# Fourteen ordering waits of GpSimd on VectorE are left out of a fused layer kernel

### Which function is being tuned?

```python
xn = layernorm(x)
# mixer: 64 states, a scan along the 512 tokens
dA = exp(A * softplus(xn @ Wd.T + bd))
dB = (dA - 1) / (A + 1e-6) * (xn @ WB.T + bB)
Ct = shifted(cumprod(dA, axis=1))            # starts at 1
Y  = (Ct * (Ct * cumsum(dB / (Ct + 1e-6), axis=1))) @ Wo.T + bo
# experts: comb[t, e] is 0 for all but 4 experts of a token
comb = 2.5 * normalized(top4(sigmoid(xn @ gate_w.T) by score + gate_b))
F  = sum_e comb[:, e] * ((silu(xn @ gate_e.T) * (xn @ up_e.T)) @ down_e.T) + shared(xn)
out = x + Y + F
```

### Which lines change?

The list of pairs is emptied, so `wait_port` returns at once for every GpSimd operation. All orders and all other semaphores stay.

```diff
 PORT_FIRST = """
-norm0:wl1 wl4:norm2 wl2:wl6 wl8:wl6 low2:h3 h5:h4 cteps0:low6 h7:low6 h11:tail0 h16:low14 cteps1:db1 low19:db1
-low25:low24 low31:low30"""
+"""
```

### What does the profiler show before the change?

How to read it: one execution, slowest core, us unless ns; L and a number is a source line. 1 busy time by engine, 2 the same in 40 slices (tenths; PEclk the granted TensorE clock), 3 DMA queues, 4 the chain that set the end, 5 groups by cost and what they waited for, 6 DMA issues and landing times. The chain is left out here.

```text
span 104.4 us, 1685 instructions
## 1 busy us (share of the span) xinstructions
PE 92.2 (88%) x425; PEld 68.1 (65%) x425; DVE 93.1 (89%) x265; ACT 72.0 (69%) x128; POOL 55.3 (53%) x67
## 2 busy tenths in 40 slices
PE   5959897879994997869999999999999999999960
PEld 2325765746673874557886888777688787878950
DVE  0657999999978999999999999999999898999980
ACT  3165999969988899958424985499982456876400
POOL 6275397464800446019925400890899708967700
PEclk9999999999999999999999999999999999999999
DMA  2899930001289799990001692899995000020013
GB/s 65 214 341 416 419 132 3 0 0 31 90 241 234 214 243 231 243 228 16 3 0 31 192 207 79 242 232 276 239 234 137 6 0 0 0 100 3 0 71 130
DMA packets 5689, 14.46 MB, mean 139 GB/s; under 512 B 1072, under 2 KB 1712, under 8 KB 5552
## 3 DMA queue, kind: packets, MB, share of 16 engines
q1 hardware_dynamic: 5392, 14.29, 49.7%
q10 hardware_dynamic: 288, 0.08, 0.3%
HBM read 13.05 MB, written 1.31 MB: 138 GB/s over the span
## 5 line engine op out<-in xcount | busy, mean ns | idle before, releaser
L401 POOL TENSOR_TENSOR hl<-h,hh 128x512 fp32r<-128x512 f32 x17 | 21.6, 1296 | 12.2 <-ACT hh L728 6.5
L720 ACT ACTIVATE silu<-gate 128x512 f32<-128x512 f32 x32 | 18.6, 591 | 8.3 <-DVE h L448 5.3
L728 ACT ACTIVATE hh<-h 128x512 fp32r<-128x512 f32 x32 | 19.8, 628 | 6.1 <-DVE h L449 1.7
L952 PE MATMUL gate<-xh,wh 128*128 128x512 f32 (+1 forms) x37 | 15.1, 408 | 0.4 <-ACT silu L720 0.4
L952 PE MATMUL y<-hh,wh 128*128 128x512 f32 (+1 forms) x36 | 13.9, 385 | 1.7 <-DVE hl L401 1.4
L658 ACT ACT_TABLE_LOAD x11 | 14.1, 1283 | 1.8 <-PEq L1097 1.6
L953 PE MATMUL gate<-xh,wl 128*128 128x512 f32 (+1 forms) x37 | 14.4, 389 | 0.0
L957 PE MATMUL gate<-xl,wh 128*128 128x512 f32 (+1 forms) x37 | 14.4, 389 | 0.0
L952 PE MATMUL up<-xh,wh 128*128 128x512 f32 x32 | 13.0, 408 | 0.4 <-DVE v L922 0.4
L957 PE MATMUL y<-hl,wh 128*128 128x512 f32 (+1 forms) x36 | 13.2, 366 | 0.0
L953 PE MATMUL y<-hh,wl 128*128 128x512 f32 (+1 forms) x36 | 13.2, 366 | 0.0
(11 more groups left out here) (117 smaller groups left out, 194.7 us busy)
## 6 DMA issues: line engine op xcount, KB each, us to landing
cb<-scratch SPq DMA_DIRECT2D x18, 256.0 KB, 6.2
w<-scratch SPq DMA_DIRECT2D x12, 256.0 KB, 4.7
w<-weights SPq DMA_DIRECT2D x2, 512.0 KB, 6.6
xt<-x_cols SPq DMA_DIRECT2D x1, 1024.0 KB, 10.4
xr<-x_rows SPq DMA_DIRECT2D x3, 256.0 KB, 8.4
out<-xt SPq DMA_DIRECT2D x3, 256.0 KB, 2.4
w<-weights SPq DMA_DIRECT2D x1, 640.0 KB, 8.1
cb<-scratch SPq DMA_DIRECT2D x4, 128.0 KB, 3.0
```

What stands on the lines that cost most here:

```text
L401: return eng.tensor_tensor(hl[:, n % SPLIT_BUFS, :], hidden(n), hh[:, n % SPLIT_BUFS, :].bitcast(F32), ALU.subtract)
L720: act.activation(silu[:, n % SILU_BUFS, :], gate_ps[n % 2][:], ACT.Silu).then_inc(silu_done, 1)
L728: act.activation(hh[:, n % SPLIT_BUFS, :], hidden(n), ACT.Copy).then_inc(high_act, 1)
L952: pe.matmul(dst, wh[:, column:column + P], high, start=first, stop=False)
```

### How fast was the old version?

| | |
|---|---|
| time, median of 3 runs | 105.95 us (105.67 to 106.23) |
| the profiled execution's own time | 105.91 us |
| its span in the trace | 104.4 us |
| TensorE matmul busy | 92.2 us (88%) |
| VectorE (DVE) busy | 93.1 us (89%) |
| ScalarE (ACT) busy | 72.0 us (69%) |
| GpSimd (POOL) busy | 55.3 us (53%), 67 instructions |

### What was predicted before the run?

From 45 us on, TensorE and VectorE, both with few gaps, were taken to set the end. Of about 1.0 us of delay, 0.4 us of slack left 0.6: 105.95 + 0.6 = 106.5 us, range 105.3 to 107.8.

### What happened to the run time?

Slower: a run takes 0.67% more time than it did.

| | before | after |
|---|---|---|
| time, median of 20 runs each | 106.17 us (105.65 to 108.5) | 107.32 us (105.92 to 109.07) |
| ratio to before | | 1.0067 (95% interval 1.0038 to 1.0096) |
| the profiled execution's own time | 105.91 us | 107.16 us |
| its span in the trace | 104.4 us | 105.6 us |
| TensorE matmul busy | 92.2 us | 93.2 us |

The kernel became slower by 0.7% by the ratio, which is 0.7 us; the two medians lie 1.15 us apart. Ratios leave out executions more than 1.5% above the fastest of their kernel.

A forecast was written before the change was run, and what follows sets the result against it.

The forecast's parts named there:

- the likeliest of the three: Whole kernel: slower was given 0.45, within half a per cent 0.33, faster 0.22.
- The port as the reason: VectorE operations with both inputs in SBUF were to stand still until GpSimd's running operation ends, up to 1.3 us.
- one small operation: VectorE operation on 8 columns, ended at 39.34 us: 1.26 us beside a GpSimd multiply, 0.17 us undisturbed.
- h16 was to cost low14 1.25 us: Near 65 us: h16 could start near 64.9 instead of 65.59, in front of low14, ending low14 1.25 us later.
- The ct_eps step and h7: Step near 44.7 instead of 46.63 us, next product near 45.9 before VectorE's low part: plus 0.7 to 1.3 us.
- Most of the 14: Most of the emptied list's waits were to change nothing, since another semaphore ended the wait; three were to matter.
- about 1.0 us of delay: Read near 86 us: slack of 0.4 us between low24 and its matmul, so 0.6 us was to reach the end.
- strongest way to faster: VectorE keeps the port between operations, its work unmoved; h16 and the low part behind start 0.7 us earlier: 105.2 us.

### Why was the prediction right?

The prediction was 106.5 us in a range of 105.3 to 107.8, slower as the likeliest of the three; measured were 107.32 us and a ratio of 1.0067, which is 0.7 us where 0.55 us had been forecast.

**The main cause.** Three of the 14 waits kept GpSimd from standing in front of VectorE: that of the product h16, and those of the first ct_eps step and the product h7 behind it near 46 us. With only these three left out the kernel was 0.9% slower (1.0054 to 1.0125). The largest hold is at h16. Without its wait h16 starts about 0.4 us ahead of VectorE's low part low14, and low14, which reads two tensors in SBUF as h16 does, stands still until h16 is over: 1.79 us in place of 0.68. The chain of waits of the changed kernel runs from this operation through the two VectorE operations behind it into TensorE, which then has work almost to the end. In all five traces in which h16 ran free low14 took 1.78 to 1.80 us, and in all four in which its wait stood, 0.68 or 0.69. With h16's wait alone put back into the changed kernel it was 0.6% faster than before (0.9909 to 0.9978) and not 0.7% slower. By the traces h16 accounts for 0.62 us and the two others for 0.37; that h16 has the larger share rests on the traces and on the kernel with its wait put back, since h16 left out alone cost nothing that the times resolve (1.0008, 0.9973 to 1.0042).

**The port as the reason: right.** The prediction read from one small operation, held for 1.1 us until a GpSimd operation ended, that an operation of VectorE with both inputs in SBUF waits for the whole of GpSimd's (the port is what the two engines take turns at). The operations that were held after the change went on when GpSimd's ended, too: low14 ended 0.56 us after h16, a little less than the 0.68 us that it takes alone. The Trainium skill says the same in "SBUF — State Buffer", section "Who interferes with whom": a VectorE instruction with two SBUF inputs contends with a GpSimd instruction that reads SBUF, and issue order decides which of them blocks. The traces agree that such operations hold each other up, and in the order for h16, which was there 0.39 us ahead of low14 (1.79 us for low14). They do not agree in the order for h7, which was there 0.46 us ahead of the low part low6 and yet ran after it (2.50 us for h7, in four of five traces).

**h16 was to cost low14 1.25 us: nearly.** It cost 1.10 to 1.12.

**GpSimd's product h5 was to start earlier, hold the low part before h4 for 1.1 us and free a small operation of VectorE of as much: right.** With the six waits before 40 us left out alone, the low part before h4 lost 1.1 us and the small operation, 1.26 us before, took 0.15.

**The ct_eps step and h7 were to hold the next low part for 0.7 to 1.3 us: wrong in the place, and too high.** In four of five traces VectorE kept the port from one operation to the next, and it was h7 that stood still, 2.5 us for a product of 1.3. What VectorE lost there is 0.45 us on an operation of 8 columns, which stood behind the ct_eps step. The predicted order was seen once, with two operations held for 1.1 us each.

**Most of the 14 were to change nothing: wrong, though it did not decide.** The prediction took the waits one by one for those that ended last. Leaving out the six before 40 us alone made the kernel 0.5% faster (0.9919 to 0.9987); 0.2 us of that is seen at 13 us, where GpSimd's four weight parts start earlier and hold a VectorE operation for less; the rest is not placed. Of the waits after 50 us, that of GpSimd's first low part near 87 us gave back about 0.2 us by the traces: VectorE's product there had waited 0.26 us before and did not wait after, while with only the three waits of the main cause left out it still waited 0.25 us.

**Of about 1.0 us of delay 0.6 us was to remain, since 0.4 us lay free between the low part low24 and its matmul near 87 us: right in size, by luck.** That slack was still there after: low24 ended at 87.96 us and its matmul started at 88.38, 0.42 us as before, so it took up nothing. The delay had reached TensorE long before, at 68.89 us, where its matmul followed the product behind the held low14. It was larger, too: VectorE lost 0.45 + 1.11 = 1.56 us at the two places, and from its low part low4 at 45 us to its last operation it took 0.65 us longer. Part of the rest goes where VectorE itself had waited before, 0.41 us at 83 us for GpSimd's quotient; after, it comes there late and does not wait. A delay that was put too low and a slack that was not used up gave about the right sum.

**The prediction's strongest way to faster was that VectorE keeps the port between its operations, so that h16 holds nothing.** It did so near 46 us, and not near 65 us, where it would have been needed. What sets this is open: in both cases GpSimd's product was waiting when a VectorE operation ended and another was next.

**What stays open.** The times with the wait of h16 alone left out (ratio 1.0008) and with the two near 46 us alone left out (1.0016) add to less than the 1.0089 of the three together, while their traces add well (0.62 + 0.37 against 0.93 us). The intervals are about 0.35% wide to each side, so this may be scatter. All 14 left out a second time gave 1.0014 (0.9971 to 1.0058): the loss of the change is small, and single sets of 12 runs do not always show it. The ratios also leave out the longest executions: without the waits near 46 us, 7 of 68 took 108.46 to 109.46 us at a granted clock of 0.984 or more, and none of the 100 with them whose clock is on record did. The one that has a trace shows h7 ahead of low6 and 2.20 us more, so in the mean over all executions the two waits near 46 us may be worth as much as that of h16.

### What carries over to other kernels?

Where two engines exchange a port, look for the operations whose duration in the trace is longer than that of their like, and see whether they end with an operation of the other engine; that excess is what the engine lost there, and it is found inside busy time, not among the waits. In this kernel a wait that only sets an order was worth keeping where the engine that would be held is on the chain and its next operations feed the engine that sets the end (low14 before h16); elsewhere it cost (the six early ones). So such waits are tried by groups along the time axis and not all at once.

### What did the runs show of the hardware that was not expected?

- GpSimd's ct_eps step, with one tensor as input, took part in this as well: 1.00 us where it took 0.62 before, standing behind low4, and it held the 8-column operation of VectorE that came next, 0.62 us in place of 0.17, until its own end.
- Who gets the port when both wait is not simply who came first. h7 was there at 46.43 us and low6 began at 46.89, and yet low6 ran first (h7 took 2.50 us); h16 was there at 65.32 us, low14 began at 65.71, and h16 ran first (1.62 us). Near 46 us one trace of five had the other order, with the same 0.14 us between the VectorE operation in front and h7.
- The granted TensorE clock fell near 36 us in the changed kernel: 0.73 from 34 to 36.5 us and 0.59 from 36.5 to 39, in part at the lower of its two levels (1.2 in place of 2.4 GHz), with matmuls of 0.63 us in place of 0.39. TensorE had waited 1.22 us for the first routed rows and 0.99 us more. Such waits alone do not tell when it falls: with h16's wait alone left out it fell as well after 0.33 and 0.99 us, and before it stayed up after 0.46 and 0.99. Near 46 us TensorE again waited for VectorE, 0.88 us for low4's result, and the kernel with the six waits before 40 us left out, whose clock fell too, was faster than before: the lower clock in this stretch cost nothing that is seen at the end.

```profile
34.00:36.50 2.50, 2.26 (x13) 1.88 (x14) 2.42 (x5) 2.37 (x5) 0.91 (x1) 0.73 0.56 123
36.50:39.00 2.50, 2.50 (x8) 1.99 (x7) 2.44 (x5) 2.44 (x5) 1.65 (x2) 0.59 1.02 263
```

These are the changed kernel's rows by stretch: the stretch, its length, the busy time of TensorE, its weight loads, VectorE, ScalarE and GpSimd, then the granted clock and the DMA columns.
